# First feed-forward layer: three f16 products of split parts, or one f32 product

## What was changed

The weights of the first layer are held in f32 (w1) and loaded straight to their places, each of the eight pieces with its own semaphore; the staging tiles, the scaling by 64, ScalarE's and GpSimd's work on them and the f16 parts go. The normed rows are kept in f32 alone (xnT). A tile is now the sum of two f32 products. The repeated product of keep_clock is f32 as well, 8 times in place of 16. The place for two rows of the layer norm's weights, which lay in the f16 rows, is a tile of its own.

```diff
-        w1h = sb("w1h", [P, KD, MT * P], f16)
-        w1l = sb("w1l", [P, KD, MT * P], f16)
+        w1 = sb("w1", [P, KD, MT * P])
...
-        stg = sb("stg", [P, 2, KD, H])
...
-        xn16 = sb("xn16", [P, 2, KD, CH], f16)
-        xnh, xnl = xn16[:, 0, :, :], xn16[:, 1, :, :]
+        ln_rows = sb("ln_rows", [P, 2, D])
+        lnrow = ln_rows[:, :, :]
...
-                ld(s_ld_stage[j % 2], stage(j), src.rearrange("(k p) n -> p k n", p=P))
+                ld(s_ld_w1[j], w1[:, :, j * H:(j + 1) * H], src.rearrange("(k p) n -> p k n", p=P))
...
                 for j in range(2, PIECES):
-
-                    sp.wait_ge(s_hi, j - 1)
-                    sp.wait_ge(s_lo, j - 1)
                     load_piece(j)
...
-                for pj in pieces_at(slot):
-                    g.wait_ge(s_hi, pj + 1)
-                    hi_w, lo_w = piece_target(pj)
-                    G.tensor_tensor(lo_w, stage(pj), hi_w, ALU.subtract).then_inc(s_lo, 1)
...
                 if p == 0:
-                    pe.wait_ge(s_xn, 4 * m + 4)
+                    pe.wait_ge(s_xn, 2 * m + 2)
                     pe.wait_ge(s_v_ev, 2 * NROT)
                 if m == 0 and half == 0:
-                    pe.wait_ge(s_hi, j + 1)
-                    pe.wait_ge(s_lo, j + 1)
+                    pe.wait_ge(s_ld_w1[j], 16)
                 for tile in range(2):
...
-                    i = 0
-                    for wpart, xpart in ((w1h, xnh), (w1l, xnh), (w1h, xnl)):
-                        if p == 0 and tile == 0 and xpart is xnl:
-                            pe.wait_ge(s_xnl, m + 1)
-                        for k in range(KD):
-                            last = M(o, wpart[:, k, ms], xpart[:, k, :], start=(i == 0), stop=(i == 5))
-                            i += 1
+                    for k in range(KD):
+                        last = M(o, w1[:, k, ms], xnT[:, k, :], start=(k == 0), stop=(k == KD - 1))
...
             def keep_clock():
-                for _ in range(16):
-                    M(hp[0][:, 0:CH], w1h[:, 0, 0:P], w1h[:, 1, 0:CH], start=True, stop=True)
+                for _ in range(8):
+                    M(hp[0][:, 0:CH], w1[:, 0, 0:P], w1[:, 1, 0:CH], start=True, stop=True)
...
-                for j in pieces_at(slot):
-
-                    act.wait_ge(s_ld_stage[j % 2], 16 * (j // 2 + 1))
-                    A(stage(j), stage(j), ACT.Copy, scale=WS).then_inc(s_ws, 1)
-                    act.wait_ge(s_ws, j + 1)
-                    A(piece_target(j)[0], stage(j), ACT.Copy).then_inc(s_hi, 1)
...
-                    for dst in (xnh, xnT):
-                        for k in range(KD):
-                            A(dst[:, k, :], misc[:, k * CH:(k + 1) * CH], ACT.Identity, bias=ln_b[:, k:k + 1],
-                              scale=ln_g[:, k:k + 1]).then_inc(s_xn, 1)
+                    for k in range(KD):
+                        A(xnT[:, k, :], misc[:, k * CH:(k + 1) * CH], ACT.Identity, bias=ln_b[:, k:k + 1],
+                          scale=ln_g[:, k:k + 1]).then_inc(s_xn, 1)
...
-                    last = A(hidden_t[:, j % 4, 2 * half + tile, :], src, ACT.Gelu, bias=b1[:, h:h + 1], scale=1.0 / WS)
+                    last = A(hidden_t[:, j % 4, 2 * half + tile, :], src, ACT.Gelu, bias=b1[:, h:h + 1])
...
-            def input_low(m):
-                v.wait_ge(s_xn, 4 * m + 4)
-                wait(v, s_hid, PAIRS * m)
-                V_.tensor_tensor(xnl, xnT[:], xnh, ALU.subtract).then_inc(s_xnl, 1)
...
-                    if m is not None and q == 0:
-                        input_low(m)
```

More of the change, by code:

```diff
@@ L154, in build_adaln_mamba_moe @@
         s_ld_eb2 = sem("s_ld_eb2"); s_ld_wa = [sem(f"s_ld_wa{i}") for i in range(2)]; s_ld_we = [sem(f"s_ld_we{i}") for i in range(NE)]
-        s_ld_stage = [sem(f"s_ld_stage{i}") for i in range(2)]
+        s_ld_w1 = [sem(f"s_ld_w1_{j}") for j in range(PIECES)]
         s_const = sem("s_const")
@@ L158, in build_adaln_mamba_moe @@
         s_row_pe = sem("s_row_pe"); s_row_v = sem("s_row_v"); s_par_v = sem("s_par_v"); s_par_a = sem("s_par_a")
-        s_ws = sem("s_ws"); s_hi = sem("s_hi"); s_lo = sem("s_lo")
         s_ex_pe = sem("s_ex_pe"); s_ex_v = sem("s_ex_v"); s_ex_a = sem("s_ex_a"); s_ex_q = sem("s_ex_q")
@@ L174, in build_adaln_mamba_moe @@
         s_b_hat = sem("s_b_hat"); s_base = sem("s_base")
-        s_x_t = sem("s_x_t"); s_xn = sem("s_xn"); s_xnl = sem("s_xnl")
+        s_x_t = sem("s_x_t"); s_xn = sem("s_xn")
         s_lg_pe = sem("s_lg_pe"); s_rt = sem("s_rt"); s_rexp = sem("s_rexp"); s_w = sem("s_w"); s_wsum = sem("s_wsum")
@@ L207, in build_adaln_mamba_moe @@
             s0 = NS * (c + 1)
-            MISC += [(s0 + 1, AMID, "o", c, s_res, c + 1), (s0 + 5, LATE, "x", c, s_xn, 4 * c + 4),
+            MISC += [(s0 + 1, AMID, "o", c, s_res, c + 1), (s0 + 5, LATE, "x", c, s_xn, 2 * c + 2),
                      (s0 + 6, AMID, "logits", c, s_rt, 5 * c + 1), (s0 + 11, EARLY, "wt", c, s_wt, c + 1),
@@ L302, in out_tile @@
             return ep[e % 2][:, t * D:(t + 1) * D]
[L304 to L314, removed]
         def place(g):
@@ L342, in build_adaln_mamba_moe @@
         mtmp = xnT[:, :, :]
-        lnrow = xn16[:, :, :, :].rearrange("p a k c -> p (a k c)").bitcast(f32).rearrange("p (r c) -> p r c", r=2)
         g1_bc = ab[:, 0, 0:D]
```

## What the kernel has to compute

```python
xn = layernorm(h, ln_g, ln_b)                                # rows of 256
abel = gelu(xn @ aw1 + ab1) @ aw2 + ab2                      # 256 -> 1024 -> 256
hx = gelu(einsum('bsd,edh->besh', xn, ew1) + eb1)            # 256 -> 512, six times
eo = einsum('besh,ehd->besd', hx, ew2) + eb2
moe = einsum('bse,besd->bsd', w_full, eo)                    # w_full: softmax over the top two
mixed = abel * (1 - gate) + (moe @ rotations) * gate
```

## Where the time went without the edit

| | before |
|---|---|
| time, median of 3 runs | 433.5 us (433.02 to 433.99) |
| profiled execution, own time | 435.85 us |
| its span on the profiled core | 434.1 us |
| spans of the cores in it | 422.4 to 434.1 us |
| TensorE busy | 384.3 us (89%) |
| TensorE weight loads | 320.6 us (74%) |
| VectorE busy | 302.7 us (70%) |
| ScalarE busy | 249.1 us (57%) |
| GpSimd busy | 177.2 us (41%) |

### Profiler output for the unedited kernel

How to read it: one execution, slowest core, us unless ns; L and a number is a source line. 1 busy time by engine, 2 the same in 40 slices (tenths; PEclk the granted TensorE clock), 3 DMA queues, 4 the chain that set the end, 5 groups by cost and what they waited for, 6 DMA issues and landing times. The chain is left out here.

```text
span 434.1 us, 6606 instructions; the slowest of 8 cores (422.4 to 434.1 us)
## 1 busy us (share of the span) xinstructions
PE 384.3 (89%) x2233; PEld 320.6 (74%) x2233; DVE 302.7 (70%) x592; ACT 249.1 (57%) x563; POOL 177.2 (41%) x182
## 2 busy tenths in 40 slices
PE   3669948898889677999998899998999999999994
PEld 3458846686678455878887787886788888888884
DVE  2518789975867896867999989889997937213014
ACT  2439046588896495497577769656356440462511
POOL 2002231878779455325646635663343602003000
PEclk9998666888888786789999999999999999999999
DMA  6898400743330000000000000000000000000000
GB/s 158 213 175 124 137 0 2 177 162 99 97 99 0 0 0 2 0 2 0 2 2 1 0 2 5 21 2 0 2 2 0 26 0 2 0 2 24 2 2 26
DMA packets 21998, 17.01 MB, mean 39 GB/s; under 512 B 9662, under 2 KB 19020, under 8 KB 21964
## 3 DMA queue, kind: packets, MB, share of 16 engines
q1 hardware_dynamic: 21692, 16.58, 15.5%
q10 hardware_dynamic: 272, 0.00, 0.0%
HBM read 15.53 MB, written 1.05 MB: 38 GB/s over the span
## 5 line engine op out<-in xcount | busy, mean ns | idle before, releaser
L556 POOL TENSOR_TENSOR y<-y,ring 128x512 f32<-128x512 f32 x63 | 80.7, 1282 | 81.4 <-DVE ring L1347 80.9
L1005 ACT ACTIVATE hid<-hp,b 128x256 f32<-128x256 f32 x128 | 53.8, 471 | 65.3 <-PE hp L758 65.3
L758 PE MATMUL hp<-xn,w1h 128*128 128x256 f16 x512 | 85.8, 280 | 4.3 <-issue 3.3
L781 PE MATMUL ep<-we,hid 128*128 128x256 f32 x384 | 86.8, 380 | 0.8 <-DVE na L1243 0.8
L781 PEld LDWEIGHTS ep<-we,hid 128*128 128x128 f32 x384 | 71.1, 190 | 10.8 <-DVE na L1243 1.3
L1342 DVE TENSOR_TENSOR_SCAN ring<-ring,state,u_bank 128x256 f32<-128x256 f32 x96 | 68.2, 735 | 4.6 <-ACT ring L902 0.3
L758 PEld LDWEIGHTS hp<-xn,w1h 128*128 128x128 f16 x512 | 50.8, 101 | 14.0 <-issue 4.6
L902 ACT ACTIVATE ring<-dts,neg_a 128x256 f32<-128x256 f32 x128 | 54.9, 497 | 2.3 <-POOL dts L546 0.8
L1336 DVE TENSOR_TENSOR u_bank<-dtx,bc_bank 128x512 f32<-128x512 f32 x64 | 44.1, 689 | 11.5 <-PE bc_bank L634 11.2
L758 PE MATMUL hp<-xn,w1l 128*128 128x256 f16 x256 | 50.5, 280 | 0.0
L1347 DVE TENSOR_TENSOR ring<-ring,bc_bank 128x512 f32<-128x512 f32 x64 | 43.9, 685 | 1.9
(11 more groups left out here) (234 smaller groups left out, 607.2 us busy)
## 6 DMA issues: line engine op xcount, KB each, us to landing
stg<-in_L_ffn_ew_dram SPq DMA_DIRECT2D x6, 512.0 KB, 4.4
we<-in_L_ffn_ew_dram SPq DMA_DIRECT2D x6, 512.0 KB, 6.2
xr<-in_L_attn_x_dram SPq DMA_DIRECT2D x4, 256.0 KB, 9.7
we<-in_L_wmod_dram SPq DMA_DIRECT2D x1, 1024.0 KB, 12.7
stg<-in_L_ffn_aw_dram SPq DMA_DIRECT2D x2, 512.0 KB, 10.3
wa<-in_L_ffn_aw_dram SPq DMA_DIRECT2D x2, 512.0 KB, 9.7
out_dram<-nr SPq DMA_DIRECT2D x3, 256.0 KB, 2.2
ring<-in_L_wmod_dram SPq DMA_DIRECT2D x1, 512.0 KB, 4.8
```

The source lines that it names most:

```text
L556: G.tensor_tensor(y[:, sc % 2, :, :], y[:, sc % 2, :, :], product(i), ALU.add).then_inc(s_y, 1)
L758: last = M(o, wpart[:, k, ms], xpart[:, k, :], start=(i == 0), stop=(i == 5))
L781: last = M(bank, hidden_t[:, (j0 + kk // ME) % 4, kk % ME, t * P:(t + 1) * P], w[:, w0 + kk, :], start=(kk == 0), stop=(kk == nk - 1))
L1005: last = A(hidden_t[:, j % 4, 2 * half + tile, :], src, ACT.Gelu, bias=b1[:, h:h + 1], scale=1.0 / WS)
```

## On the chip

Slower: a run takes 4.3% more time than it did.

| | before | after |
|---|---|---|
| time, median | 433.71 us (433.02 to 433.99, 4 runs) | 452.3 us (451.07 to 453.49, 4 runs) |
| ratio | 1 | 1.0431 (95% interval 1.0378 to 1.0483) |
| profiled execution, own time | 435.85 us | 453.49 us |
| its span on the profiled core | 434.1 us | 451.7 us |
| TensorE busy | 384.3 us | 405.0 us |

What follows compares the result with a forecast made beforehand. TensorE was taken to bound the kernel where the first layer runs. The terms 10 + 4 + 8 + 6 - 4 gave +24 us, near 457.5 us; predicted 457 us, 447 to 465, with chance 0.95 of slower.

Steps and rivals of the forecast that it cites:

- That a tile costs 0.864 us in place of 0.655: First layer on TensorE: a tile of two f32 products, 0.432 us each, takes 0.21 us more than six f16 products.
- That keep_clock, the repeated product that keeps TensorE busy, pays 1.7 us in each of its three calls: keep_clock goes from 16 x 0.109 to 16 x 0.216 us, +1.7 us three times; fewer ScalarE copies give back some.
- That behind the scan all of the added work is on the path, and ahead of it nearly all: +28 us in sum: Behind the scan 48 tiles add 10.0 us; under it 48 add 10, gaps take about 2; chunk 0 shows about 6.
- That the early stretch gives back at most about 4 us: Early stretch without ScalarE's and GpSimd's weight work: TensorE busy 26.3 of 30 us, so at most a tenth of some 60.
- That the loads, now unheld, meet an idle DMA: The first layer's weight loads, no longer held back, were to find the DMA idle; no time was put on it.
- That chunk 0 runs at a clock of 0.73 and up: Chunk 0's 32 tiles run at a granted clock of 0.73 and up, with TensorE idle 9.4 of 40 us.
- The term built on it, +6 us: Chunk 0's 32 tiles: +8 us of added TensorE work, of which about 6 us were to be seen.

## Looking back

### Why the prediction was right in its direction and its price, and too small in the relief

The forecast was 457 us, from 447 to 465; measured were 452.3 us, slower by 18.6 us where +23.5 was forecast. Stages and spans below are medians over the cores whose mean granted clock was above 0.94 (undisturbed cores). **The main cause is TensorE's own work: an f32 product of 256 columns is issued as two instructions of 0.216 us, four times the 0.109 us of an f16 one, and two such products replaced six.** With six f16 products a tile put back into the changed kernel and nothing else, the median span of undisturbed cores fell from 442.3 to 415.4 us, by 26.9 us (25.6 us when each is taken against the kernel before on its own chip).

- *That a tile costs 0.864 us in place of 0.655.* Right, and read off before the change from a neighbour: the second layer's code has 192 products and its row counts 384, at 0.216 us. After, 16 tiles took 13.81 us, 0.863 us each. The Trainium skill, FP8 and Floating Point Precision, section TensorE Precision Notes, says that true f32 takes four passes through the array; the trace agrees, with 0.432 us against 0.109 us.

- *That keep_clock, the repeated product that keeps TensorE busy, pays 1.7 us in each of its three calls.* Right. With four f32 products a call in place of eight, the time from its first product to its last fell from 149.6 to 144.4 us on core 5, the full 5.2 us.

- *That behind the scan all of the added work is on the path, and ahead of it nearly all: +28 us in sum.* Right within the spread. The added instructions are 128 x 0.208 + 5.2 = 31.8 us. From the first tile to the end the profiled execution took 31.9 us more than before (264.5 to 296.4 us, with its cores at a lower clock for part of it, see the last section), and when the change ran again 27.2 us more (291.7 us). From the last keep_clock product to the end, where TensorE has hardly a gap, both show 6.0 us for 32 tiles (62.1 to 68.1 us; the arithmetic has 6.7). The missing 0.7 us is relief: with the six f16 products put back into the change, this stretch took 61.4 us and not 62.1.

- *That the early stretch gives back at most about 4 us.* This term failed. The first tile started at 152.2 us in place of 160.6, and at 149.9 us when the change ran again: 8.4 and 10.7 us. With the splitting of weights and rows gone and TensorE's products left as they were, the median span fell by 14.0 us (411.0 against 425.0 us), 11.9 of them ahead of the first tile. The forecast took TensorE's busy time, 26.3 of 30 us, as work that must be done, so that only its gaps, a tenth, could come back. Both halves of that step missed. The gaps were no tenth: on the very core that it read, TensorE stood idle for 23.3 of the 106.6 us from 60 us to the first tile. And part of the busy time was work at a lower clock. The two windows from 60 us to the first tile, core 3, before and after (length; busy us and count of PE, PEld, DVE, ACT, POOL; clock; DMA share; GB/s):

```profile
60.00:162.30 102.30, 76.82 (x379) 62.30 (x380) 82.88 (x137) 77.14 (x165) 69.17 (x57) 0.88 0.22 67
```

```profile
60.00:151.00 91.00, 72.01 (x380) 58.76 (x380) 81.58 (x137) 62.57 (x149) 54.96 (x51) 0.92 0.26 76
```

The same 380 or so instructions of TensorE are busy for 4.8 us less at 0.92 than at 0.88, and its gaps shrink from 25.5 to 19.0 us, by 6.5 us; together the 11.3 us. ScalarE loses 14.6 us there and GpSimd 14.2 us. With ScalarE's copies alone put back into the change, the first tile came 5.4 us later, about half of the 10.7, and the median span was 3.6 us longer. What makes the rest, GpSimd's splitting or the rows' second copies, was not tried apart. The Trainium skill, TensorE: Matmul & The Clock Gate, section HAM oscillation — how this bites in real kernels, says that waits between groups of products take the clock down and the products behind them then run slow; the two windows agree, with 19.0 us of gaps at 0.92 against 25.5 us at 0.88. The falls to 0.81 told in the last section had no such wait right ahead of them.

- *That the loads, now unheld, meet an idle DMA.* Not so, and without harm: from 80 to 100 us on core 3 the DMA was busy 0.96 of the time after the change, and TensorE's clock there was 1.00.

- *That chunk 0 runs at a clock of 0.73 and up.* The core that the forecast read had 0.73 from 140 to 180 us; core 3 of the same execution had 0.87 there, and its first tile came at 162.3 us, not 166.6. So this was a matter of that core. The term built on it, +6 us, came out at +4.1 (69.0 to 73.1 us from the first tile to keep_clock's first product) to +6.4 us (75.4 us) all the same.

The steps from the kernel before to the change, by the median spans of undisturbed cores: -14.0 us for the splitting, +4.4 us for keep_clock (411.0 to 415.4), +26.9 us for the tiles, in all +17.3 us. They join end to end, so their sum is 442.3 - 425.0 by construction and proves nothing by itself. What checks them is a kernel reached another way: the kernel before with f32 products alone had 454.2 us, and 425.0 + 26.9 + 4.4 gives 456.3 us.

That the total came as near as it did is in part luck. Beside each other on one chip the change cost 16.0 us (442.3 against 426.3 us), well under the forecast +23.5, as the larger relief would have it. In the first comparison the undisturbed cores give 23.0 us (448.1 against 425.1 us), in part since the change's cores ran for stretches at a clock of 0.81 behind the first tile; the forecast knew of no such term.

### What to carry to other kernels

Before trading split f16 products for f32 ones, count instructions and not products: three f16 products are cheaper than one f32 (0.327 against 0.432 us for 256 columns), and a neighbour in the same trace that is f32 already gives the price. Weigh relief of the other engines by itself: here one diff held a gain of 14.0 us (no splitting) and a loss of 31.3 us (26.9 for f32 products in the tiles and 4.4 in keep_clock). And a TensorE that is busy nine tenths of a stretch below full clock is not full; look at the granted clock before calling its busy time a floor, and read more than one core.

### What the runs showed of the hardware

- TensorE's granted clock fell while the engine was busy nearly without a gap. The windows of core 3 after the change, between two calls of keep_clock (columns as above):

```profile
256.00:266.00 10.00, 9.53 (x51) 7.96 (x52) 8.91 (x17) 9.43 (x30) 8.38 (x7) 1.00 0.08 27
266.00:276.00 10.00, 10.00 (x45) 8.40 (x44) 8.89 (x14) 4.22 (x9) 5.39 (x6) 0.87 0.00 0
276.00:286.00 10.00, 10.00 (x49) 8.21 (x48) 4.21 (x6) 3.36 (x8) 3.41 (x3) 0.84 0.01 2
286.00:296.00 10.00, 9.92 (x50) 8.29 (x49) 9.60 (x22) 7.93 (x22) 4.33 (x6) 1.00 0.00 0
```

Single microseconds show that this is a level of its own, and no mixture of 2.4 and 1.2 GHz: each reads 0.81 from 270 to 284 us, and 1.00 before and behind (0.85 and 0.92 in the two at the edges).

```profile
268.00:269.00 1.00, 1.00 (x7) 0.91 (x6) 0.97 (x3) 0.00 (x0) 0.13 (x1) 1.00 0.00 0
...
271.00:272.00 1.00, 1.00 (x6) 0.84 (x5) 0.97 (x3) 0.16 (x1) 0.00 (x0) 0.81 0.00 0
...
283.00:284.00 1.00, 1.00 (x5) 0.87 (x4) 0.15 (x1) 0.28 (x1) 0.00 (x0) 0.81 0.00 0
...
285.00:286.00 1.00, 1.00 (x9) 0.81 (x9) 0.00 (x0) 0.00 (x0) 0.00 (x0) 1.00 0.00 0
```

The median record of a first-layer product is 437 ns there, where it is 379 ns over the whole span. The last gap before the fall, of 0.64 us, ended at 256.47 us, some 12 us ahead of it. From 260 to 300 us of that execution cores 2 and 3 read 0.93, cores 4 to 7 read 0.97, and cores 0 and 1 read 1.00. Core 0 passed from the first to the last keep_clock product in 149.6 us where core 3 took 153.9. In the kernel before, all 8 cores took 133.3 or 133.4 us. No run here shows what sets off these falls.

- A lower mean clock comes over neighbouring cores in pairs: in the 47 executions timed for the experiments, the two cores of a pair (0 and 1, 2 and 3, 4 and 5, 6 and 7) were always both above a mean clock of 0.94 or both below it. With six f16 products in the change, cores 0 and 1 took 429.1 and 431.4 us beside six cores at 410.0 to 416.4 us. The mean hides two parts: core 0 of the change run again, with a mean of 0.914, read 0.81 in every 10 us from 80 to 140 us and 1.00 from 200 to 220 us.

- The weights' loads did no harm that shows once nothing held them. On core 3 after the change the DMA was busy 0.96 of the time from 80 to 100 us, at 285 GB/s; TensorE's clock there was 1.00, and it was busy for 17.5 of 20 us:

```profile
80.00:100.00 20.00, 17.48 (x92) 14.63 (x91) 17.39 (x28) 14.43 (x33) 14.28 (x13) 1.00 0.96 285
```
